# Rounding the experts' hidden values by a second Gelu, with smaller moves of stack parts and new job orders

**Profiler page.** One profiled execution on the slowest core, in us unless ns is written; L12 is line 12 of the kernel. 1 busy time (PEld: TensorE's weight loads), 2 busy tenths in 40 slices (PEclk: granted clock), 3 DMA queues, 4 the chain that ended last, 5 costly groups with the idle time before them and its releaser, 6 DMA issues.

```text
span 392.8 us, 4995 instructions
## 1 busy us (share of the span) xinstructions
PE 315.6 (80%) x1487; PEld 212.0 (54%) x1487; DVE 248.2 (63%) x612; ACT 159.3 (41%) x251; POOL 177.6 (45%) x232
## 2 busy tenths in 40 slices
PE   2678699799994391658789999989989889989985
PEld 1466554547543150536656464745666547666663
DVE  4565367948275798787874653854544564868646
ACT  2001074426741372314052454373667525433451
POOL 3574723171311993170140313482626823794971
PEclk9999688989997586675765957979999999999998
DMA  8448303130005503012201203100000000000001
GB/s 159 116 107 155 85 4 72 43 70 13 7 14 109 134 2 108 0 35 66 67 22 40 60 4 71 24 0 3 8 1 0 28 0 2 0 0 30 0 0 54
DMA packets 14776, 16.80 MB, mean 43 GB/s; under 512 B 5598, under 2 KB 9203, under 8 KB 14743
## 3 DMA queue, kind: packets, MB, share of 16 engines
q1 hardware_dynamic: 10404, 11.44, 12.2%
q0 software_dynamic: 3600, 4.08, 4.6%
q10 hardware_dynamic: 746, 0.97, 1.1%
HBM read 4.92 MB, written 1.05 MB: 15 GB/s over the span
## 4 chain that ended last, share of the span: by engine, by line
PE 48%; DVE 23%; POOL 9%; ACT 7%; issue 7%; DMA 5%; SPq 0%; ACTq 0%; DVEq 0%; POOLq 0%
PE ps_fun L1054 6%; PE ps_tok L1044 4%; PE ps_pv L1064 4%; DVE mx L758 4%; DVE hhl L850 4%; POOL lq L515 3%; PE ps_misc L1013 3%; DVE xn L676 3%; POOL hhl L508 3%; PE ps_fun L1154 3%; DMA ctxw<-in_ctxw 2%; PE ps_misc L1072 2%; DMA qst<-qlo 2%; ACT p L554 2%; PE ps_misc L1081 2%
## 5 line engine op out<-in xcount | busy, mean ns | idle before, releaser
L850 DVE TENSOR_TENSOR hhl<-hf,hhl 128x512 fp32r<-128x512 f32 x64 | 52.5, 862 | 32.2 <-POOL hhl L508 32.1
L508 POOL CAST hhl<-hf 128x512 fp32r<-128x512 f32 x64 | 47.8, 768 | 47.3 <-ACT hf L618 37.2
L758 DVE TENSOR_REDUCE mx<-ps_tok 128x6 f32<-128x468 f32 (+1 forms) x80 | 44.7, 590 | 33.0 <-PE ps_tok L1044 32.6
L618 ACT ACTIVATE hf<-ps_fun,b 128x512 f32<-128x512 f32 x64 | 43.6, 688 | 50.7 <-PE ps_fun L1156 39.8
L554 ACT ACTIVATE p<-ps_fun 117x512 f32<-117x512 f32 (+1 forms) x88 | 49.5, 594 | 30.9 <-PE ps_fun L1054 29.8
L1054 PE MATMUL ps_fun<-qst,kst 79*117 79x512 f32 (+1 forms) x88 | 41.8, 524 | 6.8 <-ACT p L554 4.8
L413 POOL TENSOR_SCALAR veps<-mv 128x4 f32<-128x4 f32 x16 | 3.8, 239 | 92.6 <-DVE mv L669 92.4
L420 POOL DMA_DIRECT2D qst<-mthl x48 | 25.0, 529 | 41.8 <-DVE mthl L805 41.4
L1044 PE MATMUL ps_tok<-kst,qst 73*128 73x234 f32 (+1 forms) x160 | 36.6, 345 | 8.4 <-DMA qst<-qlo 4.5
L1044 PEld LDWEIGHTS ps_tok<-kst,qst 73*128 73x128 f32 x160 | 29.5, 237 | 15.6 <-DVE mx L758 7.7
L1154 PE MATMUL ps_fun<-x1buf,w1l 128*128 128x512 f32 x64 | 28.4, 444 | 3.4 <-ACT hf L618 2.4
(11 more groups left out here) (196 smaller groups left out, 609.0 us busy)
## 6 DMA issues: line engine op xcount, KB each, us to landing
qst<-qhi SPq DMA_DIRECT2D x90, 48.0 KB
qst<-qlo SPq DMA_DIRECT2D x48, 48.0 KB
kst<-karea SPq DMA_DIRECT2D x15, 87.8 KB
x<-in_x SPq DMA_DIRECT2D x4, 256.0 KB, 9.3
w1raw<-in_w POOLq DMA_DIRECT2D x1, 1024.0 KB, 6.7
w2raw<-in_w POOLq DMA_DIRECT2D x1, 1024.0 KB, 6.9
out<-xn SPq DMA_DIRECT2D x4, 256.0 KB, 2.0
kst<-karea POOLq DMA_DIRECT2D x15, 65.8 KB, 7.3
```

Source lines behind the costliest of these rows:

```text
L508: nc.gpsimd.tensor_copy(hh[:, b % HR, :], hf[:, b % HF, :]).then_inc(q["h_hi"], 1)
L618: act.activation(hf[:, b % HF, :], fun[f_of["w1", 0, b]][:, :], ACT.Gelu, bias=b1[:, b % NH:b % NH + 1]).then_inc(q["gelu_ready"], 1)
L758: nc.vector.tensor_reduce(mx[:, u % 2, t, 2 * HG * pair:2 * HG * pair + w, 0], bank[:, 0:w * MP].rearrange("p (h j) -> p h j", h=w), AX.X, ...
L850: nc.vector.tensor_tensor(hl[:, b % HR, :], hf[:, b % HF, :], hh[:, b % HR, :].bitcast(F32), ALU.subtract).then_inc(q["h_lo"], 1)
```

**Starting point.**

| | before |
|---|---|
| time, median of 3 (us) | 394.93 |
| the profiled execution's own time (us) | 394.58 |
| its span (us) | 392.8 |
| TensorE busy (us, share) | 315.6, 80% |
| VectorE busy | 248.2, 63% |
| ScalarE busy | 159.3, 41% |
| Pool busy | 177.6, 45% |
| mean granted TensorE clock, share of full speed | 0.866 |
| chain that ended last: TensorE, VectorE, Pool, ScalarE | 48%, 23%, 9%, 7% |

**Task.**

```python
x = x + _L0_xattn_ref(_layernorm(x), ctx_768, ...)   # softmax((x Wq)(y Wk)^T / sqrt(8)) (y Wv) Wo
x = x + _L0_ffn_ref(_layernorm(x), ...)
x = x + _L1_xattn_ref(_layernorm(x), ctx_768, ...)
x = x + _L1_ffn_ref(_layernorm(x), ...)

def _act_fake_quant(x, clip_factor):                 # in L0_ffn, on x and on silu(gate) * up
    scale = sigmoid(clip_factor) * max(abs(x)) / 127   # the maximum is over the whole tensor
    return clip(round(x / scale), -128, 127) * scale

# L1_ffn, D = 128, H = 256, E = 8
h = gelu(einsum('nd,edh->neh', xf, w1) + b1, approximate=False)
y = einsum('neh,ehd->ned', h, w2) + b2
out = (y * norm_g[:, None, None]).sum(axis=1)
```

**Modification.**

- `w1`: ScalarE computes Gelu twice from the same bank, once into the rounded high part `hh` and once into `hf`. Pool's copy is gone, and VectorE subtracts as before.
- Stack parts of q have 32 rows instead of 24 (the extra rows meet zeros in `kst`, which is cleared first). High parts go over the queue of SyncE, low parts over Pool's.
- The maxima job of VectorE is cut into `max` (doubling) and `mxs` (split), so other work can stand between.
- The maximum over all partitions takes one product of ones with a diagonal matrix and a reduction in place of two products and a one-row reduction.
- Five of the layer norms are applied by ScalarE (`Identity` with scale and bias); two of the twelve hidden blocks are multiplied by Pool after ScalarE has scaled `up`.
- All job orders and `FILL` are new. Value blocks `vr` and the feed-forward weights' transposes come earlier; expert jobs from `w1.7` on stand behind the last `key` job.

```diff
+SR = 32
+MASKROW, MAXROW, KROWS = 3 * SR, 3 * SR + 1, 3 * SR + 1 + 2 * HG
+LN_ACT = {2, 3, 4, 5, 6}
+H_POOL = [5, 8]
+H_DVE = [n for n in range(3 * B) if n not in H_POOL]
...
     (1, "PE"): """
-        ... w1.6 tok.3.8 tok.3.9 key.2.3 ... key.2.10 w1.7 w1.8 pva.2 w2.4 ... w1.16 on.2 key.3.0 key.3.1 w2.10
-        ... w1.22 w2.16 key.3.6 ... key.3.10 w1.23 w1.24 ... w1.36 w1.37 wo.3 w2.32 w2.33 ... w1.63 w2.58 ... w2.63 y.3
+        ... w2.1 w2.2 tok.3.8 tok.3.9 x1.1 key.2.0 ... key.3.5 key.3.6 w2.6 key.3.7 key.3.8
+        ot.2 key.3.9 wo.2 key.3.10 w1.7 w1.8 pvb.3 pva.3 w2.7 on.3 w1.9 w1.10 w2.8 ot.3 w1.11 w1.12 wo.3 w2.9 w1.13 w1.14 w2.10 w2.11
+        x1.2 w1.15 w1.16 w2.12 w2.13 w2.14 w1.17 w1.18 ... w1.62 w2.59 w1.63 w2.60 w2.61 w2.62 w2.63 y.3
...
                         for g in range(G):
-                            r = slice(ROW0[g], ROW0[g] + QR)
-                            move(qst[0:QR, u % 2, g, :], qhi[r, u % 2, :], stack_q[u % 2][g])
+                            r = slice(ROW0[g], ROW0[g] + SR)
+                            move(qst[0:SR, u % 2, g, :], qhi[r, u % 2, :], stack_q[u % 2][g])
                             if u > 0:
-                                move(qst[QR:2 * QR, u % 2, g, :], qhi[r, u % 2, :], stack_q[u % 2][g])
-                            if g == 0:
-                                sp.wait_ge(q["q_lo"], u + 1)
-                            move(qst[2 * QR:3 * QR, u % 2, g, :], qlo[r, u % 2, :], stack_q[u % 2][g])
+                                move(qst[SR:2 * SR, u % 2, g, :], qhi[r, u % 2, :], stack_q[u % 2][g])
...
+            def low_rows(u):
+                pool.wait_ge(q["q_lo"], u + 1)
+                if u >= 2:
+                    pool.wait_ge(q["key_put"], NK * (u - 1))
+                for g in range(G):
+                    pool.dma_start(qst[2 * SR:3 * SR, u % 2, g, :].bitcast(F32), qlo[ROW0[g]:ROW0[g] + SR, u % 2, :].bitcast(F32)
+                                   ).then_inc(stack_m[u % 2][g], 16)
...
+            for k, n in enumerate(H_POOL):
+                b, i3 = divmod(n, 3)
+                pool.wait_ge(q["u_moved"], k + 1)
+                nc.gpsimd.tensor_tensor(h0[0:IT[i3], b, i3, :], us[0:IT[i3], k, :], sg[0:IT[i3], n % 4, :], ALU.mult).then_inc(q["hp_ready"], 1)
...
-                if job == "w1":
-                    pool.wait_ge(q["gelu_ready"], b + 1)
-                    if b >= HR:
-                        pool.wait_ge(q["w2_done"], b - HR + 1)
-                    nc.gpsimd.tensor_copy(hh[:, b % HR, :], hf[:, b % HF, :]).then_inc(q["h_hi"], 1)
...
                         if b >= HF:
                             act.wait_ge(q["h_lo"], b - HF + 1)
+                        if b >= HR:
+                            act.wait_ge(q["w2_done"], b - HR + 1)
+
+                        act.activation(hh[:, b % HR, :], fun[f_of["w1", 0, b]][:, :], ACT.Gelu, bias=b1[:, b % NH:b % NH + 1])
                         act.activation(hf[:, b % HF, :], fun[f_of["w1", 0, b]][:, :], ACT.Gelu, bias=b1[:, b % NH:b % NH + 1]).then_inc(q["gelu_ready"], 1)
...
+            def ln_apply(n):
+                b = n % B
+                if n not in LN_ACT:
+                    return
+                act.wait_ge(q["shift_ready"], sum(k <= n for k in LN_ACT))
+                for t in range(NT):
+                    ins = act.activation(xn[:, NT * b + t, :], x[:, NT * b + t, :], ACT.Identity, bias=shift[:, b, t:t + 1], scale=rstd[:, b, t:t + 1])
+                ins.then_inc(q["xn_act"], 1)
...
+                if n in H_POOL:
+                    act.wait_ge(q["u_put"], n + 1)
+                    act.activation(us[0:w, H_POOL.index(n), :], up_bank[n % 4][0:w, :], ACT.Identity, scale=gus[0:w, 3 + i3:4 + i3]).then_inc(q["u_moved"], 1)
...
                     if job == "max":
                         dve.wait_ge(q["tok_maxed"], NTOK * (u + 1))
                         v = mx[:, u % 2].rearrange("p t h s -> p (t h) s")
                         nc.vector.tensor_copy(v[:, :, 1], v[:, :, 0]).then_inc(q["mx_doubled"], 1)
+                    if job == "mxs":
                         dve.wait_ge(q["mt_hi"], u + 1)
...
-                nc.vector.tensor_reduce(axm[:, j:j + 1], axb[:, j, :], AX.X, ALU.max).then_inc(q["part_max"], 1)
-                dve.wait_ge(q["row_put"], j + 1)
-                nc.vector.tensor_reduce(gm1[0:1, j:j + 1], bank[0:1, 0:128], AX.X, ALU.max).then_inc(q["row_max"], 1)
+                link(nc.vector.tensor_reduce(axm[:, j:j + 1], axb[:, j, :], AX.X, ALU.max))
+                dve.wait_ge(q["sd_put"], 1)
+                nc.vector.tensor_scalar(diag[:, :], ident, axm[:, j:j + 1], None, ALU.mult).then_inc(q["part_max"], 1)
+
                 dve.wait_ge(q["bc_put"], j + 1)
-                link(nc.vector.tensor_scalar(qs[:, j:j + 1], bank[:, 256:257], csc[:, j:j + 1], None, ALU.mult))
+                link(nc.vector.tensor_reduce(gm[:, j:j + 1], bank[:, 0:128], AX.X, ALU.max))
+                link(nc.vector.tensor_scalar(qs[:, j:j + 1], gm[:, j:j + 1], csc[:, j:j + 1], None, ALU.mult))
...
-                mm(bank[0:1, 0:128], axm[:, j:j + 1], ident, start=True, stop=True).then_inc(q["row_put"], 1)
-                pe.wait_ge(q["row_max"], j + 1)
-                mm(bank[:, 256:257], ones[0:1, :], gm1[0:1, j:j + 1], start=True, stop=True).then_inc(q["bc_put"], 1)
+                mm(bank[:, 0:128], ones[:, :], diag[:, :], start=True, stop=True).then_inc(q["bc_put"], 1)
```

More of the change, by code:

```diff
@@ L33 @@
 QR = HG * HD
-MASKROW, MAXROW, KROWS = 3 * QR, 3 * QR + 1, 3 * QR + 1 + 2 * HG
+SR = 32
+MASKROW, MAXROW, KROWS = 3 * SR, 3 * SR + 1, 3 * SR + 1 + 2 * HG
 VC = 32 * G
-ROW0 = [QR * g for g in range(G - 1)] + [H * HD - QR]
+ROW0 = [QR * g for g in range(G - 1)] + [H * HD - SR]
+KROW0 = [(0, QR * g) for g in range(G - 1)] + [(SR - QR, H * HD - QR)]
 STACK = [MAXROW + 2 * n for n in HEADS]
@@ new lines @@
+        tok.0.11 xt.1 max.0 xt.2 q.1 q.2 key.0.0 key.0.1 xt.3 wqt.0 key.0.2 key.0.3 tok.1.0 wqt.1 tok.1.1 tok.1.2 tok.1.3 key.0.4 key.0.5 key.0.6
+        tok.1.4 key.0.7 kt.0 tok.1.5 tok.1.6 key.0.8 key.0.9 key.0.10 pva.0 wqt.2 tok.1.7 tok.1.8 wqt.3 pvb.0 tok.1.9 tok.1.10 tok.1.11 on.0 tok.2.0
+        tok.2.1 tok.2.2 ot.0 tok.2.3 max.1 tok.2.4 tok.2.5 wo.0 tok.2.6 tok.2.7 q.3 tok.2.8 tok.2.9 tok.2.10 key.1.0 key.1.1 key.1.2 key.1.3 tok.2.11
+        key.1.4 key.1.5 key.1.6 max.2 key.1.7 key.1.8 nt.0 key.1.9 key.1.10 pva.1 key.2.0 key.2.1 key.2.2 pvb.1 key.2.3 key.2.4 on.1 tok.3.0 key.2.5
@@ new lines @@
+        tok.0.5 tok.0.6 tok.0.7 tok.0.8 tok.0.9 tok.0.10 tok.0.11 lnx0.1 lnx0.2 lnx0.3 max.0 round.0 mxs.0 round.1 round.2 q.1 q.2 tok.1.0 tok.1.1
+        tok.1.2 tok.1.3 tok.1.4 tok.1.5 tok.1.6 kt.0 tok.1.7 tok.1.8 tok.1.9 tok.1.10 tok.1.11 on.0 tok.2.0 max.1 tok.2.1 tok.2.2 tok.2.3 tok.2.4
+        mxs.1 tok.2.5 tok.2.6 tok.2.7 wo.0 tok.2.8 tok.2.9 tok.2.10 tok.2.11 q.3 max.2 mxs.2 ln.0 on.1 tok.3.0 tok.3.1 tok.3.2 tok.3.3 tok.3.4 tok.3.5
+        tok.3.6 wo.1 tok.3.7 tok.3.8 tok.3.9 tok.3.10 tok.3.11 max.3 ln.1 mxs.3 on.2 wo.2 ln.2 on.3 wo.3 ln.3
@@ L79 @@
+        ln.3 nt.3
     """,
     (0, "POOL"): """
-        lnstat.0 kstack.0 lnstat.1 lnstat.2 kstack.1 lnx0.0 lnx0.1 max.0 lnstat.3 lnx0.2 max.1 wo.0 lnx0.3 max.2 wo.1 vr.0 max.3 wo.2 wo.3 vr.1 vr.2
-        vr.3
+        vr.0 vr.1 lnstat.0 vr.2 vr.3 kstack.0 q.0 lnstat.1 lnstat.2 lnstat.3 kstack.1 lnx0.0 max.0 q.1 lnx0.1 lnx0.2 lnx0.3 q.2 max.1 wo.0 max.2 q.3
+        wo.1 max.3 wo.2 wo.3
     """,
@@ new lines @@
+        tok.2.0 key.1.5 tok.2.1 key.1.6 key.1.7 ot.0 key.1.8 tok.2.2 tok.2.3 wo.0 tok.2.4 tok.2.5 pva.1 key.1.9 key.1.10 tok.2.6 tok.2.7 x1.0 tok.2.8
+        pvb.1 tok.2.9 tok.2.10 on.1 w1.0 tok.2.11 tok.3.0 lg.0 tok.3.1 w1.1 ot.1 w1.2 tok.3.2 tok.3.3 max.2 w1.3 wo.1 tok.3.4 tok.3.5 w2.0 w1.4 w1.5
+        tok.3.6 tok.3.7 w1.6 w2.1 w2.2 tok.3.8 tok.3.9 x1.1 key.2.0 tok.3.10 key.2.1 w2.3 w2.4 tok.3.11 key.2.2 key.2.3 key.2.4 key.2.5 lg.1 max.3
+        key.2.6 key.2.7 w2.5 key.2.8 key.2.9 pva.2 key.2.10 key.3.0 key.3.1 key.3.2 pvb.2 key.3.3 key.3.4 on.2 key.3.5 key.3.6 w2.6 key.3.7 key.3.8
@@ new lines @@
+        tok.1.9 tok.1.10 tok.1.11 q.2 max.1 mxs.1 q.3 on.0 tok.2.0 tok.2.1 tok.2.2 tok.2.3 wo.0 tok.2.4 tok.2.5 ln.0 tok.2.6 tok.2.7 tok.2.8 x1.0
+        tok.2.9 tok.2.10 on.1 tok.2.11 tok.3.0 ga.0 max.2 w1.0 tok.3.1 tok.3.2 gb.0 tok.3.3 mxs.2 w1.1 wo.1 tok.3.4 tok.3.5 tok.3.6 tok.3.7 w1.2 ln.1
+        gc.0 w1.3 tok.3.8 tok.3.9 w1.4 w1.5 w1.6 tok.3.10 tok.3.11 x1.1 max.3 ga.1 mxs.3 gb.1 on.2 gc.1 wo.2 w1.7 w1.8 ln.2 on.3 w1.9 w1.10 w1.11
+        w1.12 wo.3 w1.13 w1.14 ln.3 x1.2 w1.15 w1.16 ga.2 gb.2 w1.17 w1.18 w1.19 w1.20 y.0 w1.21 w1.22 w1.23 w1.24 w1.25 gc.2 w1.26 w1.27 w1.28 w1.29
@@ new lines @@
+        key.2.5 max.3 key.2.6 key.2.7 key.2.8 key.2.9 key.2.10 key.3.0 pva.2 key.3.1 key.3.2 pvb.2 key.3.3 key.3.4 key.3.5 key.3.6 key.3.7 ot.2
+        key.3.8 key.3.9 key.3.10 w1.7 w1.8 pva.3 pvb.3 w1.9 ln.2 w1.10 ot.3 w1.11 w1.12 ln.3 w1.13 w1.14 x1.2 w1.15 w1.16 w1.17 w1.18 yt.0 w1.19 w1.20
```

(68 more changed lines are left out.)

134 lines of the change are left out of this document (60 added, 74 removed).

**Effect.** New time over old: 0.9127, so faster.

The changed kernel took 361.44 us (median of 4 runs, 358.39 to 362.26) against 395.21 us (394.11 to 397.02) for the kernel before in the same runs. The ratio is 0.9127, with a 95% interval from 0.9064 to 0.9191: 8.7% faster.

The account below looks back on a forecast made before the run. The prediction took the end to be set by a ring through Pool's copy and VectorE's subtraction, not one full engine. Gains of 16 (Gelu and order), 4 (stack moves), 3 (feed-forward) and 2 us (norms, tables): 394.9 - 25 = 370 us, range 355 to 387.

Parts of the forecast that it names:

- Pool's copy and power are on the ring: Last part, experts mixed with last attention jobs: copy and subtraction stand on the chain, Pool's 5.44 us power delays later copies.
- The tail runs at 1.45 us a unit plus 8 us: Units 13 to 63 behind attention: 51 x 1.45 = 74 us, plus about 8 for y and x1 jobs and last chain.
- The two Gelus were put at 1.38 us a unit: Expert units: a second Gelu of 688 ns makes ScalarE need about 1.38 us a unit against TensorE's 1.41.
- The subtraction was to fall from 895 towards 620 ns: VectorE's subtraction in an expert unit: from 895 ns towards the 0.62 us it takes elsewhere when Pool is quiet.
- The second Gelu and the new late order are worth 16 us: From 300 us to the end: about 71 us instead of 93, a quarter of the gain taken back, leaving 16 us.
- Putting 25 units behind attention might starve TensorE there and end at 405 us: Second attention: 1.41 us left empty per moved unit, 35 us back against 25 gained; chance of slower 0.07.
- The stack moves are worth 4 us at the start: Start: first stack waits for twelve moves issued one by one; six go to Pool's queue, worth 4 us.
- The landing of 8.66 us: Start of the kernel: the first stack was said to wait 8.66 us for its moves to land.
- Feed-forward parts 3 us: Feed-forward stage: two hidden blocks leave VectorE and maxima of 1.76 us a batch become one-product maxima, together 3 us.
- norms and tables 2 us: Fewer layer norms on VectorE and fewer table switches give 2 us.
- a sum of 25 us: Whole kernel: the total gain forecast, 394.9 - 25 = 370 us.

**Why the prediction was right, and where its sum was not.**

The kernel went from 395.2 to 361.4 us (ratio 0.9127) where 370 had been forecast, with a range of 355 to 387. The main cause is the second Gelu together with a late order in which first and second jobs of the experts alternate. With Pool's rounded copy put back alone the changed kernel took 409.1 us, and with the old late orders put back alone 422.5 us. The stack parts of q come next: with both halves of their change undone it took 378.7 us. Neither half of the pair works without the other: the second Gelu under the old orders took 427.3 us, the new orders with Pool's copy 413.5 us, both together without the rest of the change 385.3 us.

- *Pool's copy and power are on the ring (the few buffer places between an expert's two layers) and set the pace of the tail, the part behind attention.* Right. With the copy put back alone VectorE waited 38.5 us for the copies behind attention and TensorE 14.4 us for VectorE, and from the last `key` product to the end it took 121.6 us against 97.8. With the second Gelu TensorE's wait is 0.1 us, and from 300 to 320 us TensorE is busy for 20.00 of 20.00 us. Some 6 of those 24 us are products that ran slower, at a granted clock of 0.91 against 1.00; the prediction did not have that.
- *The tail runs at 1.45 us a unit plus 8 us.* A unit is one first and one second product job of an expert. Right: that gives 82 us for the unit `w1.13` onward, and from 277 us to the end of the span it took 83.5 us. Two of its terms were off without harm. The two Gelus were put at 1.38 us a unit; when they follow closely a unit takes 1.16, since each starts before the last has ended, so ScalarE had more room than I gave it. The subtraction was to fall from 895 towards 620 ns, and fell to 690; no subtraction in the trace before took less than 0.67 us.
- *The second Gelu and the new late order are worth 16 us.* By itself this size was nearly right. With only the two, the time from the first `down` product to the end of the span was 14.8 us shorter than before. What was wrong is the price of the single edit, which I took to be the same 16 us whatever the order. Within the change the swap of copy for Gelu is worth about 46 us; under the old orders it costs about 29 us with four places for split values, and 3 to 8 with six. I had priced the copy's time and not what else it did. It gave the ring four more places and released a PSUM bank after one Gelu of 0.69 us. The old orders, with rows of six `w1` jobs and then six or seven `w2` jobs, needed both. With two Gelus a unit leaves ScalarE each 1.16 us against 0.70 us of TensorE's products, so in such rows TensorE waits for ScalarE; with the alternating order it hardly waits. That it is these two effects is argued from the waits: the ring's depth was tested together with the places of eleven jobs, and the early release of the bank was not tested by itself.
- *Putting 25 units behind attention might starve TensorE there and end at 405 us.* This rival did not come true with the whole change: from 227 us to 263 us TensorE was busy for 34.07 of 36 us at the full granted clock, and from 177 to 227 for 44.53 of 50, at a clock of 0.73. With 16 fewer units inside, the stretch from the first `down` product to the last `key` product was 38.4 us shorter, against 12.8 us more in the tail. A form of the rival is real: the same orders with Pool's copy gave 413.5 us.
- *The stack moves are worth 4 us at the start.* This is the term that was mis-sized most, and in the wrong place. With 24 rows and one queue again the changed kernel took 378.7 us, so the two edits are worth 17.2 us together, but 4.3 and 5.7 alone. At the start they gave nothing that can be seen: the first token product came at 24.0 us in the changed kernel and at 23.7 with both undone. The landing of 8.66 us on which the term rested is one of the second batch's parts, whose moves start at 31.95 us, and not of the first stack. The loss lies in the later batches: 11.7 us in the rest of the first attention and 5.4 in the second. The new orders request two batches at once, which with the old moves is a row of 36 on SyncE lasting 27.6 us in the second attention, with the new ones 24 lasting 16.1 us. (A move of 32 rows carries a third more bytes; what became smaller is its issue and the number on one queue.) The page "DMA: Bandwidth & Descriptors" of the Trainium skill (section "Why a DMA increments its semaphore by 16 and not by 1") says that a transfer uses the largest number of engines up to 16 that divides the slowest dimension of both its sides, which would be 12 for 24 rows and 16 for 32. The traces show issues of 0.714 and 0.591 us, but none shows how many engines took part.
- *Feed-forward parts 3 us, norms and tables 2 us.* Old maxima and hidden blocks together measured 359.7 us, no loss at all. With norms on VectorE the kernel took 363.2 us, within the intervals. Table loads before Gelu and Exp of the late part fell by two and two, of 1.28 us each, which no run priced.

So a sum of 25 us met a gain of 34. The sum had 4 us for moves that are worth 17.2 under the new orders, and it had nothing for what the new orders cost ahead of the late part: with them and the second Gelu alone the first `down` product came 7.2 us later than before. These two errors go opposite ways, and that the rest came so near is in part luck. What of the 24 us between 385.3 and 361.4 us does not belong to the moves (about 7) was not split further; the single runs of norms and of the feed-forward parts do not show it.

Small differences here are near to the spread of one kernel. The changed kernel took 362.3 us at a mean granted clock of 0.881 and 358.4 us at 0.918, so a few microseconds between two kernels can be the clock.

One loss was inside the change all the time. Pool splits `w2` just while VectorE rounds the hidden values, and two of VectorE's operations took 2.53 and 5.25 us for their usual 0.96 and 1.02. With the split moved 34 us later they took 0.96 and 1.01, and the kernel 357.7 us, ratio 0.9003, the best version of this study. The page "SBUF — State Buffer" of the Trainium skill (section "SBUF: two separate sides") says that VectorE and GpSimd share a pair of ports as an exclusive lock that whichever starts first holds for its whole instruction, and that VectorE takes it in a two-port mode or, against an operation that reads SBUF, with two inputs in SBUF. The traces agree that the later one waits: the operation of 5.25 us started 0.65 us after Pool's subtraction of 5.08 us and ended 0.82 us after it, and the one of 2.53 us started 0.21 us after Pool's cast of 1.92 us and also ended 0.82 us after it. No trace names VectorE's mode.

**What to carry to other kernels.**

A temporary that an engine makes can also give a buffer place and an early release of its source; when you remove it, count the places and the time that the source is held, and redraw the order with it. Test an edit and the order made for it crossed, four ways, since here each alone was 5 to 7% slower and both together 2.4% faster. When an order asks for several batches of small moves at once, the issue time of one move times their number on one queue is the price. Here the two cures, shorter issues and a second queue, gained more together (17.2 us) than their single runs add up to (10.0).

**What the hardware showed that I had not expected.**

- A move of 24 rows took SyncE 0.714 us to issue, one of 32 rows 0.591 us, though it carries a third more bytes. Pool's issue took 0.503 us for 32 rows and 0.509 for 24.
- VectorE's rounding operation of 1.02 us took 5.25 us beside a subtraction on Pool of 5.08 us: it was held until Pool had ended. In the run with the old maxima the same subtraction fell on a small operation of 128x128, which took 4.54 us where it takes 0.28. The maximum over 1536 elements a row (1.75 us, one output a row) took 1.75 us as ever under Pool's split of `w1`.
- ScalarE's Gelu took 0.69 us from PSUM whether it wrote float32 or the rounded format, so a rounded copy costs as much there as the function itself. Two that follow each other took 1.16 us together and not 1.38.
- A tail with 22 us of gaps on TensorE was granted 0.91 of full speed where the same jobs with 4 us of gaps were granted 1.00.
